# Latent attention's first three batches prepared inside the loop over selected tokens of the stage before

**Trace summary.** The page is one execution under the profiler, slowest core; times in us unless marked ns, Lnnn a source line. Parts: engine busy times, 40 slices in busy tenths (PEclk is TensorE's granted clock), DMA queues, the critical chain, the costliest instruction groups (busy, mean ns, idle before and its releaser), DMA issues.

```text
span 877.7 us, 21917 instructions
## 1 busy us (share of the span) xinstructions
PE 763.2 (87%) x8578; PEld 529.5 (60%) x8578; DVE 588.6 (67%) x1661; ACT 401.2 (46%) x996; POOL 183.1 (21%) x367
## 2 busy tenths in 40 slices
PE   2569999995489999999996589999959999998997
PEld 1445555544366777777874345555536777777885
DVE  5847777766845777785765467678654777676664
ACT  2534554433434544444442156667724544543453
POOL 6103543441200100000002544452110010000000
PEclk9969999995979999999996579999979999999999
DMA  6000000000000000000000433333000000000000
GB/s 224 0 1 1 1 2 1 1 2 0 0 1 1 3 3 3 2 3 1 2 1 6 121 92 92 91 85 100 3 1 1 3 2 3 2 2 3 2 25 25
DMA packets 13764, 20.06 MB, mean 23 GB/s; under 512 B 1504, under 2 KB 12128, under 8 KB 12256
## 3 DMA queue, kind: packets, MB, share of 16 engines
q1 hardware_dynamic: 13520, 18.48, 7.3%
q10 hardware_dynamic: 144, 0.20, 0.1%
HBM read 14.35 MB, written 4.19 MB: 21 GB/s over the span
## 4 chain that ended last, share of the span: by engine, by line
PE 75%; DVE 11%; issue 5%; ACT 5%; POOL 2%; DMA 1%; DVEq 0%; SPq 0%; POOLq 0%; ACTq 0%
PE bank L1663 8%; PE bank L1735 7%; PE bank L1721 5%; PE bank L1705 4%; PE bank L1670 3%; PE bank L1761 3%; PE bank L1124 3%; PE bank L1160 3%; PE bank L617 3%; PE bank L1145 2%; PE bank L1923 2%; PE bank L1877 2%; PE bank L1864 2%; PE bank L629 2%; PE bank L1872 2%
## 5 line engine op out<-in xcount | busy, mean ns | idle before, releaser
L1460 DVE TENSOR_REDUCE arena<-bank 128x2 f32<-128x512 f32 x128 | 85.0, 688 | 39.5 <-PE bank L1124 38.3
L2253 DVE TENSOR_REDUCE arena<-bank 128x4 f32<-128x768 f32 x64 | 61.4, 959 | 62.8 <-PE bank L1705 54.9
L1268 ACT ACTIVATE arena<-bank 128x512 f32<-128x512 f32 x128 | 74.6, 594 | 40.4 <-PE bank L1145 40.0
L1663 PE MATMUL bank<-arena,w_sb 128*128 128x256 f32 x256 | 76.4, 424 | 1.3 <-ACT arena L1999 1.3
L2162 POOL TENSOR_TENSOR arena<-arena,c_sb 128x8 bf16<-128x8 f32 x32 | 9.1, 283 | 269.8 <-issue 220.3
L2020 ACT ACTIVATE arena<-bank 128x768 f32<-128x768 f32 x64 | 51.9, 811 | 25.4 <-PE bank L1727 25.4
L1663 PEld LDWEIGHTS bank<-arena,w_sb 128*128 128x128 f32 x256 | 46.1, 199 | 20.8 <-issue 14.1
L1721 PE MATMUL bank<-arena 64*64 64x192 f32 (+1 forms) x1024 | 54.9, 309 | 0.0
L1124 PE MATMUL bank<-arena 72*128 72x256 bf16 x256 | 52.5, 292 | 1.8 <-DVE arena L1460 1.1
L1721 PEld LDWEIGHTS bank<-arena 64*64 64x64 f32 x1024 | 35.1, 132 | 25.6 <-issue 22.2
L1145 PE MATMUL bank<-arena 128*128 128x256 bf16 x256 | 49.6, 277 | 0.1
(11 more groups left out here) (303 smaller groups left out, 1760.1 us busy)
## 6 DMA issues: line engine op xcount, KB each, us to landing
arena<-q_dram SPq DMA_DIRECT2D x24, 192.0 KB
arena<-k_dram SPq DMA_DIRECT2D x24, 192.0 KB
w_sb<-w_dram SPq DMA_DIRECT2D x2, 1538.5 KB, 10.6
q_dram<-arena SPq DMA_DIRECT2D x24, 64.0 KB, 3.0
k_dram<-arena SPq DMA_DIRECT2D x24, 64.0 KB, 2.0
x<-x_dram SPq DMA_DIRECT2D x4, 256.0 KB, 4.5
out_dram<-x SPq DMA_DIRECT2D x4, 256.0 KB, 2.3
arena<-arena SPq DMA_DIRECT2D x32, 4.0 KB
```

Of the source, the lines that this page charges most:

```text
L1268: act.activation(a_pT[:, u % (2 * GROUP), :, :].rearrange("p k t -> p (k t)"), bank[2 + u % 2][:, :], ACT.Exp).then_inc(S["p"], 1)
L1460: dve.tensor_reduce(a_mx[:, i % 2, :, u % GROUP], bank[s % 2][:, :].rearrange("p (h k) -> p h k", h=HALVES), AX_X, ALU.max, negate=True).t ...
L1663: ins = pe.matmul(to[:, j * T:(j + 1) * T], w_sb[:, at:at + P], g_zT[b % 2][:], start=True, stop=True)
L2253: dve.tensor_reduce(g_mx[:, s, :, :, i].rearrange("p h j -> p j h"), two_banks(0)[:, :, 0:SPAN].rearrange("p j (h k) -> p j h k", h=HALVES ...
```

**Timings so far.**

| | us |
|---|---|
| median of three runs | 879.48 |
| the runs | 881.36, 876.52, 879.48 |
| the profiled execution, its own time | 879.51 |
| its span from the first to the last instruction | 877.7 |

**Reference program.**

```python
x = x + 0.5 * ffn0(layernorm(x))       # F1
x = x + attn0(layernorm(x))            # L, linear attention
x = x + 0.5 * ffn0(layernorm(x))       # F2
x = x + 0.5 * ffn1(layernorm(x))       # R1, the first route stage
x = x + attn1(layernorm(x))            # A, latent attention
x = x + 0.5 * ffn1(layernorm(x))       # R2, the second route stage

def attn1(x):                          # 16 heads of 8 features, latent of 32
    q = (x @ Wq + bq).reshape(B, S, H, Dh)
    latent = x @ Wl + bl
    k = (latent @ Wk + bk).reshape(B, S, H, Dh)
    v = (latent @ Wv + bv).reshape(B, S, H, Dh)
    attn = softmax(einsum('bihd,bjhd->bhij', q, k) * SCALE)
    return einsum('bhij,bjhd->bihd', attn, v).reshape(B, S, D) @ Wo + bo
```

**Modification.** The latent stage's batches 0, 1 and 2 (`EARLY` = 3) are prepared in R1's loop over selected tokens. Round b of the loop holds, for n = b - 3 from 0 to 2: on TensorE `turn_y(n)` behind the scores, `project_qk(n)` behind the second turn of the weights, `project_v(n)` at the round's end; on ScalarE the copy of yT ahead of the exponentials, `copy_k(n)` behind the copy of the turned weights, `copy_v(n)` at the end; on VectorE `copy_q(n)` ahead of the round's sum and `normalise_batch(n)` at the end of round n + 2. 1/sqrt is computed for two tiles at a time: the addition of epsilon and the Newton step on Pool (`root_start`, `root_end`), Ln and Exp on ScalarE. Pool splits q and k of batch n in round n + 4, q ahead of the null product, k behind it, and fills the value tiles in rounds 0 and 1. The constants are computed at the end of rounds 1 and 2. All this goes through bank 0, so `heavy_turn(b, 0)` now writes the upper half of bank 7, in both route stages. SP spills and gathers batches 0 to 2 ahead of its main loop. The latent buffers begin further up in the arena (`LATENT_AT`). The latent stage itself begins with the scores; VectorE takes the first maximum behind the last statistics and two operations, and completes 1/sqrt for the other ten tiles behind the eleventh maximum (`norm_rest`).

```diff
+        EARLY = PREP
+        LEAD_EARLY = 0
+        LATENT_AT = 5248
+        ROOT_LINKS = 5
@@ latent_prepare_gpsimd(pool, S)
+            def root_start(n):
+                pool.wait_ge(S["begin"], ROOT_LINKS * n + 1)
+                at = slice(n * HALVES, (n + 1) * HALVES)
+                pool.tensor_scalar(rs_a[:, 0, at], mean_var[:, at, 1], 1e-5, None, ALU.add).then_inc(root_in, 1)
+
+            def root_end(n):
+                pool.wait_ge(root_out, S["roots_before"] - EARLY + n + 1)
...
+                link(pool.tensor_tensor(t, l, l, ALU.mult))
+                link(pool.tensor_tensor(t, t, v, ALU.mult))
+                link(pool.tensor_scalar(t, t, -0.5, 1.5, ALU.mult, ALU.add))
+                pool.tensor_tensor(rstd[:, at], l, t, ALU.mult).then_inc(S["begin"], 1)
@@ latent_sync
-            sp.wait_ge(filled, FILLED)
-            for j in range(2):
-                spill(0, j)
+            sp.wait_ge(filled, FIRST_FILLS)
+            for n in range(EARLY):
+                for j in range(2):
+                    spill(n, j)
+                for j in range(2):
+                    for part in range(PARTS):
+                        gather(n, j, part)
@@ latent_vector
+            dve.wait_ge(*prev)
...
+            link(aggregate(dve, range(TILES - HALVES, TILES)))
+            link(dve.tensor_scalar(rs_a[:, 0, rest], mean_var[:, rest, 1], 1e-5, None, ALU.add))
+            dve.sem_inc(root_in, 1)
...
-            normalise_batch(0)
-            copy_q(0)
-            split(dve, S, 0, 0)
-            split(dve, S, 0, 1)
...
+                    if LEAD_EARLY <= s < B * AH:
                         top(*divmod(s, AH))
+                    if s == LEAD - 2:
+                        norm_rest()
@@ route_tensor, heavy
+                n = b - S["first"] - 3
+                early = ahead_of and 0 <= n < EARLY
                 heavy_scores(b)
+                if early:
+                    latent_turn(n)
...
                 heavy_turn(b, 1)
+                if early:
+                    latent_qk(n)
...
                     project_v(b + 1)
+                if early:
+                    latent_v(n)
+                if ahead_of and n in (-2, -1):
+                    constants(n + 2)
@@ route_scalar, heavy
                 copy_turned(b)
+                if ahead_of and 0 <= n + 1 < EARLY:
+                    root(n + 1)
+                if early:
+                    latent_k(n)
                 if not last:
                     copy_k(b + 1)
                     copy_v(b + 1)
+                if early:
+                    latent_v(n)
@@ route_gpsimd, null_values
+                n = b - S["first"] - 2
+                if ahead_of:
+                    if n < 0:
+                        fill_values(2 * (n + 2))
+                    if 0 <= n < EARLY:
+                        root_start(n)
+                    if 0 <= n - 2 < EARLY:
+                        split(pool, ahead_of, n - 2, 0)
                 pool.wait_ge(S["hp"], 4 * b + 4)
...
+                    if 0 <= n < EARLY:
+                        root_end(n)
+                    if 0 <= n - 2 < EARLY:
+                        split(pool, ahead_of, n - 2, 1)
@@ route_vector, heavy
+                if ahead_of and 0 <= n + 1 < EARLY:
+                    tokens_in(n + 1)
                 dve.wait_ge(S["hs_psum"], b + 1)
...
                     token_stats(dve, S, b - 1)
+                if ahead_of and 0 <= n < EARLY:
+                    latent_q(n)
                 dve.wait_ge(S["ho_psum"], b + 1)
...
+                if ahead_of and 0 <= n + 1 < EARLY:
+                    latent_normalise(n + 1)
```

More of the change, by code:

```diff
@@ L1079, in value_columns, with latent_prepare_tensor, constants @@
                 .rearrange("p n (j c) -> p n j c", j=GROUP)[:, :, :, at:at + width]
[L1081 to L1093, removed]
+        def latent_prepare_tensor(pe, S):
+            def constants(step):
+                if step == 0:
+                    pe.matmul(bank[0][:, 0:2 * D], w("a_lT", LATENT), w("a_kv", LATENT), start=True, stop=True)
+                    for n in range(2):
+                        ins = pe.matmul(bank[0][:, 2 * D + n:2 * D + n + 1], w("a_kv", LATENT + 1)[:, n * D:(n + 1) * D],
+                                        w("a_bl", LATENT + 1), start=True, stop=True, skip_group_check=True)
+                    ins.then_inc(S["kv_psum"], 1)
+                else:
+                    pe.wait_ge(S["kv"], 1)
+                    pe.matmul(bank[0][:, 0:D], a_bkv[:, 1:2].to_broadcast([P, P]), w("a_o"), start=True, stop=False,
+                              skip_group_check=True)
+                    pe.matmul(bank[0][:, 0:D], c("ones", 1), w("a_bo", 1), start=False, stop=True,
+                              skip_group_check=True).then_inc(S["kv_psum"], 1)
@@ L1109, in project_v @@
+                pe.matmul(to[:, 0:T], w("a_q"), a_yT[:], start=True, stop=True).then_inc(S["q_psum"], 1)
             def project_v(n):
+                to = bank[0 if n < EARLY else 7]
                 pe.wait_ge(S["kv"], KV0 + 2 * n + 1)
@@ L1278, in copy_back @@
                 act.activation(a_oT[:], bank[7][:, 0:T], ACT.Copy).then_inc(S["oT"], 1)
[L1280 to L1284, removed]
             for b in range(1 - PREP, B + 1):
-                ahead, now, behind = b + PREP < B, 0 <= b < B, b >= 1
+                ahead, now, behind = EARLY <= b + PREP < B, 0 <= b < B, b >= 1
                 for u in range(AH):
@@ L1452, in copy_q, with latent_lead_vector @@
                 wait(dve, S["split"], 2 * SPLIT * (n - 1) + SPLIT)
-                dve.tensor_scalar(a_q[:], bank[7][:, 0:T], w("a_bq"), SCALE_A, ALU.add, ALU.mult).then_inc(S["q"], 1)
+                dve.tensor_scalar(a_q[:], bank[0 if n < EARLY else 7][:, 0:T], w("a_bq"), SCALE_A, ALU.add, ALU.mult)\
+                   .then_inc(S["q"], 1)
+            return tokens_in, normalise_batch, copy_q
+        def latent_lead_vector(dve, S):
             def top(n, u):
@@ L2123, in route_scalar @@
             copy_v(S["first"])
+            if ahead_of:
+                root, copy_constants, latent_y, latent_k, latent_v = latent_prepare_scalar(act, ahead_of)
             def heavy(b, parity, first, last):
+                n = b - S["first"] - 3
+                early = ahead_of and 0 <= n < EARLY
                 if not first:
                     copy_heavy_out(b - 1)
+                if early:
+                    latent_y(n)
                 heavy_exponentials(b, 0)
@@ L2475, in heavy @@
                    .then_inc(S["ho"], 1)
+                if ahead_of and 0 <= n + 1 < EARLY:
+                    latent_normalise(n + 1)
             every_batch(S, heavy)
-            aggregate_early(dve, S)
-            heavy_output(S["last"] - 1)
+            if ahead_of:
+                heavy_output(S["last"] - 1)
+                dve.wait_ge(stats, S["batches_before"] + B - 1)
+                aggregate(dve, range(EARLY * HALVES, TILES - HALVES))
+            else:
+                aggregate_early(dve, S)
+                heavy_output(S["last"] - 1)
             add_heavy(S["last"] - 1)
```

178 lines of the change are left out of this document (120 added, 58 removed).

**After the run.** Change in run time: -1.3%.

| | us |
|---|---|
| kernel before, median of four runs | 879.33 (876.52 to 881.36) |
| changed kernel, median of four runs | 867.75 (865.39, 865.60, 869.90, 869.98) |
| ratio, 95% interval | 0.987 (0.9825 to 0.9915) |
| profiled execution of the changed kernel | 865.39, span 863.6 |

What follows compares the result with a forecast made beforehand. It saw a full loop, bound by TensorE, followed by a nearly empty stretch of single-file preparation. 879.5 - 26.1 + 1.8 + 0.5 + 2.1 + 5.6 + 5.5 + 0.3 = 869.2 us, own range 865 to 874, eight in ten 861 to 876.

Steps and rivals of the forecast that it cites:

- last statistics to first maximum: Latent stage's front: first maximum of scores follows the loop's last statistics after 0.6 us, starting 23.0 us earlier.
- run-up to the thirteenth maximum: Latent stage's first maxima on VectorE, with norm_rest and a normalise: 10.5 us instead of 13.6, gain 3.1.
- fills, round 0: Loop rounds 0 and 1: Pool's memsets of value tiles hold up VectorE's one-hot picks; +0.5 us (0 to 1.2).
- round 3: Loop round with batch 0: TensorE gains the turn, q and k projections and v projection; +2.1 us.
- round 4: Loop round with batch 1: copy_k(1) waits for batch 0's second split; 13.3 us, +5.6, of which TensorE stands still 3.3.
- round 5: Loop round with batch 2: wait for batch 1's split, Pool-VectorE port and slow clock; 13.2 us, +5.5 (3.3 to 6.5).
- round 6 and tail: Loop's end: round 6 pays only 0.3 us for VectorE's product h_o beside a split; round 7 as before.
- The wait on a_kf: Rounds 4 and 5: copy_k(n) writes a_kf only after all ten split steps of batch n-1; round 4 +5.6, round 5 +3.3.
- The port: Port pair shared by Pool and VectorE: splits delay picks and normalise 1 to 2 us in round 5, h_o 0.3 each.
- (a): Rival: the a_kf wait costs nothing, rounds 4 and 5 cost only TensorE's 2.1 each; 862.0 us; chance 0.15.
- (b): Rival: clock falls in round 4, stays at 1.2 GHz to the loop's end; loop +34, 887 us; chance 0.06.
- (c): Rival: first turned scores wait for place_tops behind batch 2's gathers, losing some 8 of 26 us; 877 us; chance 0.08.

Runs made afterwards that it cites:

- f3_two_kf_thin: The changed kernel with two a_kf buffers and early Pool splits of 16 of 256 columns (batches 0 to 2 not computed); 863.05 us in one run.
- e1_two_kf: The changed kernel with two buffers for the copied k (a_kf) instead of one; median of four 862.83 us, ratio 0.9818 to the kernel before.
- e5_bank7_only: The kernel before with only the first turn of the weights moved to the upper half of bank 7; 877.68 us in one run.
- g1_again: The changed kernel itself, nothing altered, profiled a second time; 870.60 us.
- g2_again: The changed kernel itself, nothing altered, profiled a third time; 867.18 us.

**Why the prediction was right, step by step.**

| step | predicted | measured |
|---|---|---|
| last statistics to first maximum | -23.0 | -22.9 (0.70 for 23.62) |
| run-up to the thirteenth maximum | -3.1 | -4.0 (9.65 for 13.62) |
| constants, rounds 1 and 2 | +1.8 | +1.8 |
| fills, round 0 | +0.5 | 0.0 |
| round 3 | +2.1 | +1.8 |
| round 4 | +5.6 | +5.2, +4.7, +4.7 in three profiles |
| round 5 | +5.5 | +5.6, +7.3, +5.9 |
| round 6 and tail | +0.3 | -0.3, -0.9, -0.1 |
| sum (of the first profile) | -10.3 | -12.8 |

*The front.* Both terms hold. The run-up was put too long by 0.9: between two fours of maxima 0.18 was lost and not 0.35, and `norm_rest` took 0.80 (491.42 to 492.22) and not 1.1, as VectorE's narrow operations stand closer than the Pool steps by which they were priced.

*The wait on a_kf.* The chain that the prediction counted is the one in the trace: null product, root, second split, copy of k, copy of q, v projection. The split ended 10.6 us into round 4 (11.4 predicted), the round 12.4 (13.3) where the clock held. By f3_two_kf_thin TensorE's own work is 9.56, so it lost 2.84 to the wait (3.3 predicted). What e1_two_kf gives back shows that this one buffer was most of what rounds 4 and 5 cost beyond the added matmuls: 6.3 us of some 7.1 in the first profile.

*Round 5* came out right in size; its parts were less well known. Work 9.56, the port with Pool 0.8 (1 to 2 predicted), the wait 0.7 on top, and 2.2 for the clock make 13.27 in the first profile. Without the clock's fall the round is 11.06, with port and wait both in it, and the prediction counted 11.0 for the wait alone: the losses of this round cover each other, and the prediction set them one on top of the other. Its 13.2 is not a sum of its parts either (11.0, the port's 1 to 2 and half of some 5 us for the clock come to more), but was chosen below the 14 that it names. So the close agreement of this term, 5.5 and 5.6, is in part luck. The clock is the term that varies: 13.27 to 14.98 in three profiles, past the 14.2 that the upper bound of 6.5 allowed.

*The fills* are hidden: VectorE's picks of round 0 took 1.98 beside Pool's null product and a memset, and round 0 is 6.20 against 6.19.

*The port.* The rule of the Trainium skill (SBUF — State Buffer, section "Who interferes with whom") that a VectorE operation with both inputs in SBUF is blocked by a Pool operation that reads SBUF was without a row then. The runs agree with it: h_o, 0.42 without Pool, takes 0.63 and 0.87 beside a split. The sum ahead of it, with one input from PSUM, stays at 0.41 beside a split in e1_two_kf. The 0.3 that the prediction put into round 6 for h_o did not show: that round took its 7.69.

*What the sum does not hold.* The sum of the first profile is 2.5 us better than predicted. Of this, 1.3 is not found again behind the front, while 2.6 more come from its earlier start, which lies ahead of all that was changed; so its time is 3.8 us better (865.39 against 869.2). The median of four is 1.5 better (867.75). Behind the front the changed kernel's three profiles need 370.8, 371.7 and 372.5 us, the one of before 369.5; but e5_bank7_only, with the latent stage of before, needs 371.1. So a cost of one or two us in the latent stage is neither shown nor excluded.

*The rivals.* (a) The wait is there; its price of 862.0 is near what the kernel without the wait came to (862.83). That they are so near is chance: e1_two_kf still pays 0.8 for the port, which the rival left out, and its front is shorter than predicted. (b) The clock came back within round 5 in all three profiles, and round 6 took its 7.69 us. (c) The first turned scores of the changed kernel follow the scores with no idle time, so `place_tops` was in time (TensorE's timeline):

```profile
491.96 0.63 PE L1167 MATMUL bank<-arena 128*128 128x256 bf16 x2
```

**What to carry to other kernels.**

When a preparation is moved from an empty stage into a full loop, count in file the work of the slowest helper engine over one round, and look for buffers of which there is one: in the steady part of the old place a whole batch lay between writer and reader, in the new one they meet in the same round. The trace of before had a warning, a row of the run-up where batches follow close on one another:

```profile
496.90 0.47 ACT L1248 ACTIVATE arena<-bank,arena 128x256 f32<-128x256 f32 x1 [5.31 <-POOL arena L1311]
```

The copy of batch 2's k waited 5.31 us for Pool's split there; the copies from 514.7 us on never did. One more buffer was worth 5 us here (867.75 to 862.83; from the loop's start to the end 455.2 against 459.1 to 460.8), more than a third of the change's gain. The wait on TensorE cost its 2.9 us and then 2.6 to 3.9 us by the slow clock, while several losses in one round covered each other, so that they are measured by removing one at a time and not by adding them up.

**What the runs showed of the hardware.**

- Seven needless matmuls in a gap of 2.9 us kept the granted clock at 1.00 and saved 2.6 to 3.9 us of the 26 to 27 us that the two rounds took without them.
- In the same kernel the clock fell in different places: in the first profile within the wait of 2.88 us (stretch 448 to 450 of a round from 437.3), in g1_again and g2_again only in the following wait of 1.04 us (stretch 454 to 456 of a round from 441.1). So the price moved from one round to the next. Without the longer wait ahead of it, the one of 1.04 us left the clock at 1.00.
- The loop's tail took 11.10 to 12.66 us, the longer the earlier the clock fell in it.
- The same instructions ahead of the loop brought its start to between 404.5 and 408.2 us; two profiles at these ends had granted clocks of 0.95 and 0.75 from 190 to 200 us. This difference is as large as the effect of one edit here, so a single time of a kernel doesn't tell two edits apart, while lengths counted from the loop's start do.
- VectorE's normalise (two instructions, all in SBUF) took 0.60 alone and 1.49 beside a split; four picks took 1.04 where the splits were narrow, 1.74 beside a split in e1_two_kf and 1.98 beside the null product and a memset.
